# Activations as the stationary operand of the last products, and a rearranged start, in an audio-tower kernel

## The diff under test

The output products of attention and of the last layer take tokens as the stationary operand: the result comes out with tokens on partitions, and both turns with the identity, with their copies (AO, FO), are gone. The shared second layer uses two row halves in place of zero-padded weights. x's first quarter is sent without its rows 36 to 127 being cleared. Three of the four sums in the start go to GpSimd, the constant 1.3 moves into the interpolation, and the transform works on two row halves. xs holds each half once, not twice. The first group's score operands are made in four parts of one signal and two of both. The constants ch are sent by SyncE, behind wa. Three dummy activations (Sqrt, Sigmoid, Softplus) are left out, and the order around attn_out and squares2 changes.

```diff
             def attn_out(g):
                 pe.wait_ge(z_cp, 4 * g + 4)
-                for half in range(2):
-                    for c in range(2):
-                        for o in range(2):
-                            at = F * c + R * o
-                            z = ZS[:, g % 2, half, :].rearrange("p (b c n) -> p b c n", b=2, c=2)[:, :, c, :]
-                            last = mm(ps[at:at + R, 7, 0:TB].rearrange("p (b n) -> p b n", b=2),
-                                      outW[:, half, R * o:R * o + R], z, start=(half == 0), stop=(half == 1))
+                for t in range(4):
+                    for half in range(2):
+                        for c in range(4):
+                            q0, q1 = R * c, min(R * c + R, P)
+                            last = mm(ps[q0:q1, 7, t * F:(t + 1) * F], ZS[:, g % 2, half, t * P + q0:t * P + q1],
+                                      outW[:, half, :], start=(half == 0), stop=(half == 1))
                 last.then_inc(ao_mm, 1)
-
-            def attn_out_T(g):
-                pe.wait_ge(ao_cp, g + 1)
...
             def layer2(g, k):
-                n = 3 * g + k
-                if n >= 2:
-                    pe.wait_ge(l2_act, n - 1)
+                if g >= 1 and k == 0:
+                    pe.wait_ge(l2_act, 3 * g)
...
                 else:
+                    pe.wait_ge(l2_act, 3 * g + 2)
                     pe.wait_ge(l1_dve, 2 * g + 2)
-                    for c in range(2):
-                        for m in range(2):
-                            at = WF["w2s"][0] + c * 128 + F * m
-                            o = ps[F * m:F * m + F, 3 + n % 2, 0:TG].rearrange("p (b c n) -> p b c n", b=2, c=2)
-                            last = mm(o[:, :, c, :], wf[:, at:at + F],
-                                      H1[:, g % 2, E, 0:TB].rearrange("p (b n) -> p b n", b=2),
-                                      start=True, stop=True)
+                    for m in range(2):
+                        for c in range(2):
+                            at = WF["w2s"][0] + F * m
+                            last = mm(ps[F * m:F * m + F, 3 + c, 0:TB], wf[F * c:F * c + F, at:at + F],
+                                      H1[F * c:F * c + F, g % 2, E, 0:TB], start=True, stop=True)
                 last.then_inc(l2_mm, 1)
...
-                for c in range(2):
-                    o = ps[F * c:F * c + F, OUT_BANK[g], 0:TB].rearrange("p (b n) -> p b n", b=2)
-                    mm(o, b3s[:, c * F:(c + 1) * F], WT[:, 2 * g:2 * g + 2, :], start=True, stop=False)
-                for k in range(3):
-                    for c in range(2):
-                        o = ps[F * c:F * c + F, OUT_BANK[g], 0:TB].rearrange("p (b n) -> p b n", b=2)
-                        r = H2[:, g % 2, k, :].rearrange("p (b c n) -> p b c n", b=2, c=2)[:, :, c, :]
-                        last = mm(o, wf[:, WF["w3"][0] + k * F:WF["w3"][0] + (k + 1) * F], r,
-                                  start=False, stop=(k == 2))
+                for t in range(4):
+                    b, c = divmod(t, 2)
+                    for q0, q1 in ((0, F), (F, P)):
+                        mm(ps[q0:q1, OUT_BANK[g], t * F:(t + 1) * F], WT[:, 2 * g + b, q0:q1], b3s[:, c * F:(c + 1) * F],
+                           start=True, stop=False)
+                    for k in range(3):
+                        for q0, q1 in ((0, F), (F, P)):
+                            last = mm(ps[q0:q1, OUT_BANK[g], t * F:(t + 1) * F],
+                                      H2[:, g % 2, k, t * P + q0:t * P + q1],
+                                      wf[:, WF["w3"][0] + k * F:WF["w3"][0] + (k + 1) * F],
+                                      start=False, stop=(k == 2))
                 last.then_inc(l3_mm, 1)
-
-            def result_T(g):
-                pe.wait_ge(fo_cp, g + 1)
...
             for i, cols in enumerate((slice(0, 4 * P), slice(4 * P, NB * P))):
-                sp.wait_ge(pad_set, i + 1)
                 if i:
+                    sp.wait_ge(pad_set, 1)
                     sp.wait_ge(pad_pool, 1)
...
                 for i in range(4):
                     b = 4 * q + i
-                    t = mm(ps[0:P, q, i * 128:(i + 1) * 128], poly[:, b * P:(b + 1) * P], cf[:, slice(*CF["dft"])],
-                           start=True, stop=True)
+                    for c in range(2):
+                        k0 = WIN * c
+                        t = mm(ps[0:P, 2 * q + c, i * F:(i + 1) * F], poly[k0:k0 + WIN, b * P:(b + 1) * P],
+                               cf[k0:k0 + WIN, slice(*CF["dft"])], start=True, stop=True)
...
-                dve.wait_ge(poly_done, q + 1)
-                dve.wait_ge(gauss_done, q + 1)
-                v.scalar_tensor_tensor(poly[:, cols], poly[:, cols], 1.2, gauss[:, cols],
-                                       ALU.add, ALU.add).then_inc(sum_done, 1)
+            dve.wait_ge(poly_done, 4)
+            dve.wait_ge(gauss_done, 4)
+            v.tensor_tensor(poly[:, 12 * P:], poly[:, 12 * P:], gauss[:, 12 * P:], ALU.add).then_inc(sum_done, 1)
...
+            for q in range(3):
+                cols = slice(4 * q * P, 4 * (q + 1) * P)
+                pool.wait_ge(poly_done, q + 1)
+                pool.wait_ge(gauss_done, q + 1)
+                v.tensor_tensor(poly[:, cols], poly[:, cols], gauss[:, cols], ALU.add).then_inc(sum_pool, 1)
...
-            n = rows.stop - rows.start
-            xr = xs[:, rows, :].rearrange("p t (k a r) -> p t k a r", k=2, a=2)
-            return xr[:, :, :, 0, :], xr[:, :, :, 1, :], xn[:, rows, :].unsqueeze(2).broadcast_to([P, n, 2, R])
+            return xs[:, rows, 0:R], xs[:, rows, R:2 * R], xn[:, rows, :]
...
+PARTS = ((0, 0, 2), (1, 0, 3), (0, 1, 4), (1, 1, 5), (2, None, 6), (3, None, 5))
...
+            def y_part(i):
+
+                p, b, bank = PARTS[i]
+                cols = columns_of(b)
...
-                mm(ps[:, PAIR_BANK[p], 0:TG], scoreW[:, slot:slot + 2].rearrange("p h r f -> p (h r f)"), XT[:, 0, :],
+                mm(ps[:, bank, cols], scoreW[:, slot:slot + 2].rearrange("p h r f -> p (h r f)"), XT[:, 0, cols],
                    start=True, stop=True).then_inc(yd_mm, 1)
...
-                        pe.wait_ge(yd_lo, pair + 1)
+                        pe.wait_ge(yd_lo, (5 if half else 3 if bb else 1) + i)
```

More of the change, by code:

```diff
@@ L202, in build @@
         s_mm, s_act, z_mm, z_cp = (sem(s) for s in ("s_mm", "s_act", "z_mm", "z_cp"))
-        ao_mm, ao_cp, ta_mm, h2_done = (sem(s) for s in ("ao_mm", "ao_cp", "ta_mm", "h2_done"))
+        ao_mm, h2_done = (sem(s) for s in ("ao_mm", "h2_done"))
         mirrored, packed = sem("mirrored"), sem("packed")
@@ L210, in build @@
         l1_mm, l1_act, l1_dve, l2_mm, l2_act = (sem(s) for s in ("l1_mm", "l1_act", "l1_dve", "l2_mm", "l2_act"))
[L211 to L212 removed]
+        wb_mm, mix_done, l3_mm, res_done = (
+            sem(s) for s in ("wb_mm", "mix_done", "l3_mm", "res_done"))
         out_done = [sem("out_done0"), sem("out_done1")]
@@ L218, in build, with columns_of, y_bank @@
         second, rest = slice(8, 16), slice(16, 2 * NB)
+        def columns_of(b):
+            return slice(0, TG) if b is None else slice(b * TB, (b + 1) * TB)
         unit_of = [(bb, half) for half in range(2) for bb in range(2)]
+        def y_bank(g, k):
+            return 7 if k == 1 and g in (1, 2) else 6
         def stage_read(eng, g, k):
@@ L288, in _ @@
                     pe.wait_ge(taps_in[q], 16)
-                mm(ps[:, 4 + q, 0:4 * P], cf[:, slice(*CF["interp"])], tapsT[:, 4 * q * P:4 * (q + 1) * P],
+                rows = TAPS if q == 0 else 128
+                mm(ps[:, 4 + q, 0:4 * P], cf[0:rows, slice(*CF["interp"])], tapsT[0:rows, 4 * q * P:4 * (q + 1) * P],
                    start=True, stop=True).then_inc(interp_mm, 1)
@@ L347, in x_transpose @@
                     for c in range(4):
-                        t = nc.tensor.transpose(xt[R * c:R * c + R, i, 0:P], xs[:, 4 * g + i, R * c:R * c + R],
+                        t = nc.tensor.transpose(xt[R * c:R * c + R, i, 0:P], xs[:, 4 * g + i, R * (c % 2):R * (c % 2) + R],
                                                 ident16[0:P, 0:P])
@@ L353, in y_project @@
                 pe.wait_ge(xt_cp, g + 1)
-                if g == 1 and k == 0:
+                if g == 1:
                     pe.wait_ge(packed, 2)
+                    pe.wait_ge(yd_lo, 5)
                 else:
-                    pe.wait_ge(y_lo, 2 * g + k - 2)
+                    pe.wait_ge(y_lo, 2 if g == 2 else 2 * g + k - 2)
                 for i in range(4):
-                    last = mm(ps[R * i:R * i + R, 6, 0:TG], scoreP[:, k, i, :], XT[:, g % 3, :],
+                    last = mm(ps[R * i:R * i + R, y_bank(g, k), 0:TG], scoreP[:, k, i, :], XT[:, g % 3, :],
                               start=True, stop=True)
                 last.then_inc(y_mm, 1)
-            def y_pair(p):
-                if p == 0:
+            def y_part(i):
+                p, b, bank = PARTS[i]
```

(74 more changed lines are left out.)

134 lines of the change are left out of this document (59 added, 75 removed).

## The program it belongs to

```python
interp  = cubic_interpolate_1d(signal, 0.25)             # four points per sample
kw      = 0.5 * (windows + 1.3)**2 + 0.5 * exp(-0.5 * (windows - 0.7)**2)
M       = abs(fft(kw))                                   # 64 bins, mirrored
Mt      = M * sigmoid(M - 0.12 * max(M))
h       = soft_minimum(Mt, 0.9 * max(M))
n       = layernorm(h)
q, k, v = n @ Wq, n @ Wk, n @ Wv
h       = h + relu((sigmoid(q @ k.T * 8) @ v) @ Wo)      # 8 heads
n       = layernorm(h)
shared  = relu(relu(n @ sW1 + b) @ sW2 + b) @ sW3 + b
expert  = relu(relu(n @ eW1 + b) @ eW2 + b) @ eW3 + b    # 4 experts
gates   = softmax(n @ gW + gb);  top2 -> softmax -> weights
h       = h + shared + sum(weights * chosen experts)
```

## Baseline

| | before |
|---|---|
| median of 3 runs | 176.49 us (175.88 to 179.6) |
| profiled execution, its own time | 176.44 us |
| span of the profile | 174.6 us |
| TensorE busy | 158.1 us (91%) |
| VectorE, ScalarE, GpSimd busy | 116.5, 115.1, 52.4 us |
| first product of x's second part | 7.11 us from the start |
| first sigmoid of scores | 31.03 us |
| one group of the last stage, unbroken chain on TensorE | 6.68 us (151.02 to 157.70) |
| last sum to res | 170.35 us, 0.42 us long |

### Profiler output for the unedited kernel

The page is one execution under the profiler, slowest core; times in us unless marked ns, Lnnn a source line. Parts: engine busy times, 40 slices in busy tenths (PEclk is TensorE's granted clock), DMA queues, the critical chain, the costliest instruction groups (busy, mean ns, idle before and its releaser), DMA issues.

```text
span 174.6 us, 5624 instructions
## 1 busy us (share of the span) xinstructions
PE 158.1 (91%) x2296; PEld 92.3 (53%) x2296; DVE 116.5 (67%) x293; ACT 115.1 (66%) x158; POOL 52.4 (30%) x94
## 2 busy tenths in 40 slices
PE   7898664699899999999999999999999989999980
PEld 2378322344455566565665574454655746556450
DVE  2397998757988878686854859876388765454520
ACT  2398974769777887979797977457265634555400
POOL 4000029781564872827061523425000000000000
PEclk9999889879999999999999999999999999999998
DMA  4920000065197768586757000000001001011012
GB/s 147 203 101 0 4 0 0 25 180 152 64 235 179 179 194 207 163 211 179 182 162 198 5 4 0 4 0 0 6 0 35 18 11 33 0 29 29 4 32 56
DMA packets 14697, 14.10 MB, mean 81 GB/s; under 512 B 1288, under 2 KB 14444, under 8 KB 14608
## 3 DMA queue, kind: packets, MB, share of 16 engines
q1 hardware_dynamic: 14240, 13.32, 29.0%
q10 hardware_dynamic: 432, 0.43, 0.8%
HBM read 9.14 MB, written 4.60 MB: 79 GB/s over the span
## 4 chain that ended last, share of the span: by engine, by line
PE 70%; DVE 16%; ACT 6%; DMA 3%; issue 2%; DVEq 0%; ACTq 0%
PE ps L416 16%; PE ps L396 13%; PE ps L526 6%; PE ps L545 6%; PE ps L585 5%; PE ps L554 4%; PE ps L428 3%; DMA area<-x_in 3%; PE ps L387 3%; PE ps L594 2%; PE ps L570 2%; PE ps L437 2%; PE ps L359 2%; PE ps L348 1%; PE ps L462 1%
## 5 line engine op out<-in xcount | busy, mean ns | idle before, releaser
L1156 ACT ACTIVATE probs<-ps 125x1000 f32<-125x1000 f32 x64 | 62.0, 1004 | 12.5 <-PE ps L396 9.1
L416 PE MATMUL ps<-probs,xn 124*32 124x250 f32 (+1 forms) x512 | 39.5, 380 | 0.3 <-DVE ZS L806 0.3
L396 PE MATMUL ps<-YS,XT 128*32 128x500 f16 x448 | 34.3, 375 | 0.0
L416 PEld LDWEIGHTS ps<-probs,xn 124*32 124x32 f32 (+1 forms) x512 | 16.3, 110 | 11.7 <-issue 1.1
L1182 ACT ACTIVATE H2r<-ps,wf 128x500 f32<-128x500 f32 x16 | 10.8, 676 | 13.9 <-PE ps L545 13.9
L806 DVE COPY ZS<-ps 128x250 f32<-128x250 f32 x32 | 13.3, 416 | 7.7 <-PE ps L416 7.7
L1014 DVE TENSOR_TENSOR area<-H2r,ps 128x500 f32<-128x500 f32 x16 | 10.8, 674 | 9.5 <-ACT H2r L1182 8.9
L1173 ACT ACTIVATE area<-ps,wf 128x500 f32<-128x500 f32 x24 | 15.9, 672 | 1.5 <-PE ps L526 1.5
L545 PE MATMUL ps<-area,wf 128*64 128x500 f32 x64 | 16.2, 585 | 0.0
L1211 POOL TENSOR_TENSOR norm<-norm,half_neg 125x4 f32<-125x4 f32 (+1 forms) x5 | 6.9, 1396 | 29.3 <-DVE norm L759 29.3
L396 PEld LDWEIGHTS ps<-YS,XT 128*32 128x32 f16 x448 | 11.7, 96 | 7.3 <-ACT probs L1156 2.6
(11 more groups left out here) (159 smaller groups left out, 267.3 us busy)
## 6 DMA issues: line engine op xcount, KB each, us to landing
YS<-y_stage SPq DMA_DIRECT2D x56, 125.0 KB, 3.1
y_stage<-YP SPq DMA_DIRECT2D x14, 250.0 KB, 3.4
tower_out<-res SPq DMA_DIRECT2D x8, 124.0 KB
wf<-wf_in SPq DMA_DIRECT2D x1, 712.0 KB, 9.0
wa<-wa_in SPq DMA_DIRECT2D x1, 512.0 KB, 8.2
area<-x_in SPq DMA_DIRECT2D x1, 210.9 KB
cf<-cf_in ACTq DMA_DIRECT2D x1, 192.5 KB, 2.9
ch<-ch_in ACTq DMA_DIRECT2D x1, 160.0 KB, 3.5
```

The source lines that it names most:

```text
L396: last = mm(ps[k0:k1, 2 * (n % 2) + j, 0:TG].rearrange("p (h n) -> p h n", h=2), XT[:, g % 3, (2 * bb + cj) * P + k0:(2 * bb + cj) * P + k ...
L416: last = mm(ps[R * hh:R * hh + R, 4 + bb, half * TB:(half + 1) * TB], xn[0:keys, 4 * g + 2 * bb + cj, :], probs[0:keys, n % 3, hh, :], sta ...
L1156: fn(probs[:, n % 3].rearrange("p (j h) n -> p j (h n)", j=2), ps[0:P, 2 * (n % 2):2 * (n % 2) + 2, 0:TG], ACT.Sigmoid, scale=SCORE_SCALE) ...
```

## Forecast, written ahead of the run

TensorE was taken to bound the kernel where most of the change acts. Terms of -1.5 - 0.5 + 0.5 - 2 gave -3.5 us, with a little more for vanishing stalls: 172.5 us, range 168.5 to 176.5.

## Timing with the edit

Run time went down by 3.7%.

The changed kernel takes 169.72 us (median of 4 runs, 168.8 to 170.32) against 176.34 us for the kernel before; the ratio is 0.963, with a 95% interval of 0.957 to 0.969. The forecast was 172.5 us in a range of 168.5 to 176.5. The profiled execution took 169.56 us, its span is 167.7 us.

The account below looks back on a forecast made before the run.

Parts of the forecast that it names:

- The sum of 3.5 us: Whole kernel: -1.5 for the last stage's groups, -0.5 for its end, +0.5 for attention, -2 for the start.
- the groups of the last stage: Last stage: each group changes by -0.44 - 0.42 + 0.67 = -0.2 us, eight of them by -1.5 us.
- a matter of weight loads: layer3: 48 f32 loads about 40 ns apart, about 2.15 us with the f16 ones, against 1.27 plus 0.21 before.
- the rival way to slower: layer3: loads don't overlap across halves, 62 ns each, adding 8.4 us, about 181 us; slower by over 2% given 0.09.
- Attention's output product: Attention: 64 loads at 19 to 25 ns, 1.2 to 1.6 us against 0.85 + 0.44; nothing, or +1 us over the stage.
- The shared layer: layer2's shared part in the last stage: falls from 0.84 to about 0.42 us a group, on four quarters of the array.
- The end: End of the last stage: loses one copy and its transpose, -0.5 us.
- The start: Start, a chain through DMA, ScalarE and VectorE: about -2 us in all; the spectra's loads take as long as before.
- x is sent earlier: Start: x is sent earlier, with less beside it, about -0.7 us.
- narrower splits of xs: Start: narrower splits of xs give -0.2 us.
- the first scores' operands in parts: Start: the first scores need quarters of the products instead of halves, -0.7 us.

## Afterwards

### Why the prediction was right in its direction and range, and which steps missed

**The main cause** is a shorter last stage: 5.06 of the 6.77 us in the profile. About 3 us of it is TensorE work taken out of the groups (6.68 us a group before, 6.35 after), and 2.1 us lies at the end, where a copy, a turn and their waits stood between the last product and the last sum. With the last layer alone turned round (tokens stationary, no copy and no turn behind it), the last stage fell by 3.03 us, 62.26 to 59.23, and the kernel's ratio was 0.982. The turn of attention's last product gave 0.78 us more, the shared second layer on four quarters 1.31 us. The other 2.03 us come from the attention stage, and there only together with the new order of work: both output products in the new form but in the old order left the stage at 55.09 us (54.99 before; 56.19 in a second such profile, with 1.3 us of waits for transfers), and the order brought it to 53.15. The granted clock was 1.00 in these two stages in every profile.

**The sum of 3.5 us was too small.** It was -1.5 for the groups of the last stage, -0.5 for its end, +0.5 for attention and -2 for the start. The profile has about -3 for the groups, -2.1 for the end, -2.0 for attention and +0.3 for the start with the first two groups. The direction is right. That the time lies in the range is in part luck: 2 us forecast for the start did not come, and some 5 us that were not forecast came in the last stage and in attention.

**The last layer was to become a matter of weight loads.** This was the step on which the most hung, and it was mis-sized. The layer was to take 2.15 us a group, for 48 load instructions at 40 ns. It took 1.58 us. Instructions into one column half start 57 ns apart, near the pace of their 64 moving columns (the interpolation's f32 instructions of 500 columns came 0.42 us apart at full clock, which is 54 ns for 64), and the two halves run side by side, so one starts every 27 to 28 ns; loads lie beside the products of the other half. The 40 ns were read from eight loads at the end of the kernel before, and those were followed by products of 128 columns. The Trainium skill ("TensorE: Matmul & The Clock Gate", LDWEIGHTS (loading the stationary operand)) gives a load its columns divided by 1.2, in ns. The estimate from that for 64 columns is 53 ns; one half's pace of 57 ns is close to it, but over the two halves it is half of that. Against the 1.39 + 0.44 us of before that is -0.25 us a group in the rows and -0.19 in the group's time, where +0.23 was forecast. For the same reason the rival way to slower, 62 ns a load one after another and 181 us, did not come. When the instructions into one half were issued in a row instead of alternating, the last stage grew by 1.0 us only, as TensorE still ran the halves side by side.

**Attention's output product** was to be worth nothing, at 19 to 25 ns a load. Its 64 instructions started 14 ns apart over four quarters of the array, 56 ns within one, and took 0.90 us against 1.29 with the turn. The same page of the Trainium skill (Wait — 56ns, not 53.3ns?) says that starts never come closer than about 25 ns; over the four quarters together this trace shows 14.

**What pays is the turn that is gone, not the product.** The Trainium skill, "TensorEngine Tiling (Array Packing)", When to Use Tiling, gives the swap of operands, with column tiles, for a moving side of at most 64 columns. Of the two forms here that is the new one (64 moving columns; 250 before), so that rule leads back to the old form, and for the products alone the traces agree: 1.39 us before and 1.58 after in the last layer, 0.85 and 0.90 in attention. The new form wins because the 0.44 us of the turn go, 0.25 and 0.39 us net.

**The order of work** had no term in the prediction. A product made shorter has to find its next operand ready: with the new products in the old order, the transposes of xs waited for the bank that the second norm's transposes share (0.7 us in three groups, a wait that the kernel before does not show), the score loads' waits for the sigmoid grew from 1.4 to 3.6 us, and the stage did not get shorter. One step later the wait for the bank was gone and the stage was 1.94 us shorter. Which of the moved pieces did it stays open.

**The shared layer** was to save 0.42 us a group and saved 0.16 (1.31 in eight groups). The product did fall to quarters, but from its first instruction to the next product it takes 0.58 us, not 0.42, since each group's third part needs both banks and TensorE waits for ScalarE's relu: its loads stood idle 0.40 us before it and 0.38 us behind it. The diff has this wait, and the prediction gave it no price. That the wait is what keeps the rest back is read from the trace; no run took it away.

**The end** was to give 0.5 us and gave 2.1 (from the first second-layer product of the last group to the last sum: 9.10 us before, 6.99 after). Before, the last layer's last product ended at 168.37 us and the last sum began at 170.35: a copy, a turn and the waits around them, for two groups, took 1.98 us. Now the product ends at 163.53 and the sum begins at 163.58. The prediction counted one copy and its turn, and that too low.

**The start** was to give 2 us and gave nothing. The kernel with everything but the rearranged start reached its last sum at 162.51 us, 1.07 us before the changed one; it had its first sigmoid at 30.80 us (31.14) and its third group 21.43 us later (22.28). In the changed kernel TensorE waited 1.47 us for transferred operands right before that third group, in the other 0.45 us. Of the terms, "x is sent earlier" held for the first quarter (first product at 3.65 us, 4.4 to 4.9 in the kernels with the old start) and is not shown for the rest: the second quarter's first product came at 6.50 and 7.10 us in two profiles of the new start, at 6.67 to 7.11 in five of the old.

TensorE had finished the first quarter early and stood idle for 1.75 us, and the granted clock was at half from 7.0 to 10.5 us: the interpolation's loads came 0.83 us apart instead of 0.42, and the last transform ended at 14.62 us, 14.07 before. The second profile with the new start shows the same (2.15 us idle, then half clock from 7.5 us). With the old start TensorE was idle there for 0.46 to 1.26 us in five profiles, and after its first rise the clock stayed full until 17.7 us or later. So the longer gap and the half clock come together, but that the one causes the other is not shown: with eight products put into the gap the clock had not yet risen when they began. That kernel does show the price: its three quarters, at full clock from 9.56 us on, took 2.96 us instead of 4.48, while the added products held them back by 2.5 us.

Then the table load for Sqrt, which before lay beside the transforms (12.73 us), came behind the last squares (15.28 to 16.56 us): the last Sqrt of mag ended at 17.76 instead of 16.79 us. Putting it back gave 0.3 us up to the first sigmoid. From the end of that Sqrt to the first sigmoid the changed kernel took 0.86 us less than the kernel before, near the 0.9 us forecast for narrower splits of xs and for the first scores' operands in parts, but no run has these two alone.

### What to carry to other kernels

Where a product's result has to be turned afterwards, ask whether its operands can change places: many small products on halves or quarters of the array may cost little more than a few long ones (here 0.05 to 0.19 us a group), and the copy, the wait and the turn behind them vanish, most visibly at the very end. Then look at the neighbours of the shortened work, for shared banks and waits that were hidden under it; here a third of the gain needed the order of work to be moved by a step. In a start that is a chain, an operand that comes earlier may only lengthen TensorE's wait for the next one: here it did, the granted clock was at half behind it, and the start gave nothing.

### What the runs showed of the hardware that was not expected

- Products and loads on different column halves or quarters run side by side: one instruction of 64 moving f32 columns per 57 ns and half, 28 ns over two halves, 14 ns over four quarters.
- The order in the program mattered little: with the halves in a row TensorE brought the other half's loads and products forward (a bias product started at 142.389 us, two products earlier in the program at 142.441 and 142.499), and the last stage grew by 1.0 us in 57.2.
- Idle stretches of 1.75 and 2.15 us in the start (to 6.50 and 7.10 us) were followed by half clock from 7.0 to 10.5 and from 7.5 to 10.9 us, at 0.83 us in place of 0.42 an f32 instruction of 500 columns; behind idle stretches of 0.46 to 1.26 us at the same place the clock stayed full. That the idle time is the cause is not shown.
- Two executions of the same instructions can differ in when the clock first rises: the same two products of the first quarter, begun at 3.65 us, took 1.10 us in one profile and 2.03 us in another.
